# A macaron block with a mixture of experts: from every expert on every token to token rows sorted by expert

**Trace summary.** One profiled execution on the slowest core, in us unless ns is written; L12 is line 12 of the kernel. 1 busy time (PEld: TensorE's weight loads), 2 busy tenths in 40 slices (PEclk: granted clock), 3 DMA queues, 4 the chain that ended last, 5 costly groups with the idle time before them and its releaser, 6 DMA issues.

```text
span 569.1 us, 13780 instructions
## 1 busy us (share of the span) xinstructions
PE 532.5 (94%) x4032; PEld 497.8 (87%) x4032; DVE 428.6 (75%) x1402; ACT 289.9 (51%) x882; POOL 169.0 (30%) x184
## 2 busy tenths in 40 slices
PE   2999999999999978799799998988999999999997
PEld 2999999999898867588678877768999999999997
DVE  5967767767977767989998998864776776777673
ACT  4544444444446474666476675333444444444443
POOL 5621222000110215369558659850000000000000
PEclk9999999999999988899999999986999999999999
DMA  8800000000000000000000000000000000000000
GB/s 257 263 2 2 1 0 1 0 0 0 1 2 1 1 1 1 0 2 2 0 2 1 1 2 2 1 0 2 11 10 12 18 9 9 18 9 9 11 20 20
DMA packets 11578, 10.01 MB, mean 18 GB/s; under 512 B 2192, under 2 KB 11536, under 8 KB 11536
## 3 DMA queue, kind: packets, MB, share of 16 engines
q1 hardware_dynamic: 11104, 9.35, 5.2%
q10 hardware_dynamic: 432, 0.14, 0.1%
HBM read 7.38 MB, written 2.10 MB: 17 GB/s over the span
## 4 chain that ended last, share of the span: by engine, by line
PE 78%; DVE 13%; issue 4%; ACT 2%; DMA 1%; SPq 1%; DVEq 1%; ACTq 0%
PE bank L1125 21%; PE bank L1127 20%; PE bank L1126 20%; PE bank L1154 5%; PE bank L1322 4%; DVE M L963 3%; PE bank L1337 1%; PE bank L1313 1%; PE bank L1135 1%; DVE dtq L888 1%; DVE gxn L852 1%; DVE bc L933 1%; PE bank L1306 1%; DMA x<-u_dram 1%; DVE xc L933 1%
## 5 line engine op out<-in xcount | busy, mean ns | idle before, releaser
L458 ACT ACTIVATE M<-bank,prob 128x128 f32<-128x128 f32 x256 | 94.2, 368 | 153.1 <-PE bank L1127 136.3
L1125 PE MATMUL bank<-w1h,turned_hi 128*128 128x256 f32 (+1 forms) x576 | 168.2, 292 | 2.3 <-DVE w1l L711 2.3
L1127 PE MATMUL bank<-w1h,turned_lo 128*128 128x256 f32 (+1 forms) x576 | 164.6, 286 | 0.0
L1126 PE MATMUL bank<-w1l,turned_hi 128*128 128x256 f32 (+1 forms) x576 | 162.7, 282 | 0.0
L746 DVE SCALAR_TENSOR_TENSOR M<-bank,prob,M 128x128 f32<-128x128 f32 x256 | 89.4, 349 | 75.8 <-ACT M L458 74.3
L1125 PEld LDWEIGHTS bank<-w1h,turned_hi 128*128 128x128 f32 x576 | 110.7, 192 | 4.1 <-DVE turned_lo L733 2.2
L1126 PEld LDWEIGHTS bank<-w1l,turned_hi 128*128 128x128 f32 x576 | 110.7, 192 | 0.2
L1127 PEld LDWEIGHTS bank<-w1h,turned_lo 128*128 128x128 f32 x576 | 110.3, 191 | 0.0
L1125 PE MATMUL bank<-w2h,turned_hi 128*128 128x256 f32 x288 | 105.2, 365 | 2.1 <-DVE turned_lo L751 2.0
L305 POOL TENSOR_TENSOR rstd<-ve,half_neg 128x1 f32<-128x1 f32 x32 | 18.0, 563 | 262.2 <-DVE ve L721 262.2
L1154 PE MATMUL bank<-ident,M 128*128 128x128 f32 x288 | 78.8, 274 | 4.3 <-DVE turned_lo L751 2.4
(11 more groups left out here) (155 smaller groups left out, 1007.6 us busy)
## 6 DMA issues: line engine op xcount, KB each, us to landing
out_dram<-x SPq DMA_DIRECT2D x16, 128.0 KB, 1.7
x<-u_dram SPq DMA_DIRECT2D x3, 512.0 KB, 5.5
xc<-wg_up_dram SPq DMA_DIRECT2D x4, 256.0 KB, 4.5
zs<-wg_up_dram SPq DMA_DIRECT2D x4, 256.0 KB, 5.0
xc<-w_in_t_dram SPq DMA_DIRECT2D x3, 264.0 KB, 6.7
xc<-w_down_dram SPq DMA_DIRECT2D x4, 128.0 KB, 4.9
zs<-w_down_dram SPq DMA_DIRECT2D x4, 128.0 KB, 5.4
x<-u_dram SPq DMA_DIRECT2D x1, 384.0 KB, 4.5
```

Source lines behind the costliest of these rows:

```text
L458: act.activation(sil[:, r % 3, :], bank[1 + r % 3][:, 0:I], ACT.Silu, scale=prob[:, s, e:e + 1]).then_inc(F.silu, 1)
L1125: pe.matmul(out_ap, lhs[0], rhs[0], start=first, stop=False)
L1126: pe.matmul(out_ap, lhs[0], rhs[1], start=False, stop=False)
L1127: return pe.matmul(out_ap, lhs[1], rhs[0], start=False, stop=last)
```

**Starting point.**

| stretch of the span, us | stage | PE busy, us | ACT busy, us | DVE busy, us | POOL busy, us |
|---|---|---|---|---|---|
| 20 to 195 | first feed-forward | 171.47 | 86.84 | 131.42 | 31.13 |
| 195 to 380 | state-space | 168.20 | 107.16 | 159.13 | 113.82 |
| 380 to 569 | second feed-forward | 182.85 | 86.47 | 125.53 | 10.87 |

**Task.**

```python
def block(x):                                 # 2048 tokens x 256, 8 sequences of 256
    x = x + 0.5 * ffn(layernorm(x))           # the same ffn weights twice
    x = x + ssd(layernorm(x))                 # in-projection, conv, silu, chunked scan, gate, rmsnorm, out-projection
    x = x + 0.5 * ffn(layernorm(x))
    return x

def ffn(x):                                   # D = 256, I = 128, 8 experts, top 2
    shared = silu(x @ shared_gate_w) * (x @ shared_up_w) @ shared_down_w
    logits = x @ router_w
    top_val, top_idx = top_k(logits, 2)
    probs = zeros_like(logits).at[arange(T)[:, None], top_idx].set(sigmoid(top_val))
    xin = probs.T[:, :, None] * x[None]       # zero for an expert that a token did not choose
    gate, up = split(einsum('etd,edf->etf', xin, gate_up_w), 2, axis=-1)
    expert_out = einsum('eti,eid->etd', silu(gate) * up, down_w)
    return shared + expert_out.sum(axis=0)
```

**Patch.** Rows sorted by expert.

Each feed-forward stage now has two phases.

- The routing phase goes over the 16 tiles. It makes the shared expert, the router's logits and the two best experts of each token. From counts by matmul it works out a place for each of the token's two rows. ACT scales the normalised row by its share, and POOL scatters it by an indirect DMA (one for each tile and choice, 32 in all) to `slots_in` in DRAM, sorted by expert.
- The block phase goes over 39 blocks of 128 rows, each of one expert (16 x 2 full ones and up to 7 more for the remainders). SP loads a block at a row number read from SBUF, PE transposes and multiplies it with that expert's weights at a column read from SBUF, and SP stores the 128x256 result to `slots_out`.

POOL then gathers the results by indirect DMAs that add into `x` (32 in each feed-forward stage). All products of the feed-forward stages are one native float32 matmul in place of three float32r ones, and their weights are no longer split. The state-space stage keeps its products, but its first ones now come after the block phase, and the gathers of the first stage stand in POOL's program before and within the state-space stage.

The diff, cut to its core:

```diff
+    NB = TOP * T + E - 1
+    CAP = (T + 1) * P
+    SPARE = NB - TOP * T
...
+    slots_in = nc.dram_tensor("slots_in", (E * CAP + SPARE * P, D), F32).ap()
+    slots_out = nc.dram_tensor("slots_out", (NB * P, D), F32).ap()
...
+        wsh = sb("wsh", [P, KD, CG + E])
+        w1 = sb("w1", [P, KD, E * CG])
+        w2 = sb("w2", [P, (1 + E) * D])
...
+            def blocks(F):
+                def load(b):
+                    at = sp.value_load(of_row[0:1, b:b + 1], min_val=0, max_val=E * CAP + (SPARE - 1) * P)
+                    if b >= 4:
+                        sp.wait_ge(B.xT, nb_(F, b - 3))
+                    sp.dma_start(xg[:, b % 4, :], slots_in[bass.ds(at, P), :]).then_inc(loads(F, b, 0)[0], 16)
+                def store(b):
+                    sp.wait_ge(*out_signal(F, b))
+                    sp.dma_start(slots_out[b * P:(b + 1) * P, :], yo[:, b % 4, :]).then_inc(stores(F, b, 0)[0], 16)
+                sp.wait_ge(F.blk, 1)
+                if F is FFN[0]:
+                    sp.wait_ge(cleared, 16 * (E + SPARE))
+                for s in range(2):
+                    sp.wait_ge(*sent(F, s, NG // 2))
+                for b in range(4):
+                    load(b)
+                for b in range(NB):
+                    store(b)
+                    if b + 4 < NB:
+                        load(b + 4)
+            blocks(FFN[0])
+            blocks(FFN[1])
...
+            def scatter(F, g):
+                pool.wait_ge(F.pos, g + 1)
+                for j in range(G):
+                    t = G * g + j
+                    for c in range(TOP):
+                        pool.wait_ge(F.sc, TOP * t + c + 1)
+                        pool.indirect_dma_start(out=slots_in, out_offset=bass.IndirectOffsetOnAxis(ap=pos[:, t, c:c + 1], axis=0),
+                                                in_=rows[g % 2][:, c, j, :], in_offset=None).then_inc(sent(F, g, 0)[0], 16)
+            def gather(F, g):
+                if g == 0:
+                    pool.wait_ge(F.back, 1)
+                    for b in range(4):
+                        pool.wait_ge(*stores(F, b, len(range(b, NB, 4))))
+                for c in range(TOP):
+                    for t in range(G * g, G * g + G):
+                        if c or g >= 2:
+                            pool.wait_ge(*combined(F, t, c))
+                        if c == 0:
+                            pool.wait_ge(F.added, t + 1)
+                        pool.indirect_dma_start(out=x[:, t, :], out_offset=None, in_=slots_out,
+                                                in_offset=bass.IndirectOffsetOnAxis(ap=back[:, t, c:c + 1], axis=0),
+                                                compute_op=ALU.add).then_inc(combined(F, t, 0)[0], 16)
...
+            root(FFN[0], 0)
+            root(FFN[0], 1)
+            for g in range(NG):
+                if g + 2 < NG:
+                    root(FFN[0], g + 2)
+                scatter(FFN[0], g)
+            for c in range(len(chunks)):
+                split_late(c)
+            gather(FFN[0], 0)
+            group_root(0)
+            gather(FFN[0], 1)
+            group_root(1)
...
+                if n == -2:
+                    gather(FFN[0], 2)
+                if n == 1:
+                    gather(FFN[0], 3)
...
+            root(FFN[1], 0)
+            root(FFN[1], 1)
+            for g in range(NG):
+                if g + 2 < NG:
+                    root(FFN[1], g + 2)
+                scatter(FFN[1], g)
+            for g in range(NG):
+                gather(FFN[1], g)
...
+            def scale_rows(F, t):
+                g, j = divmod(t, G)
+                act.wait_ge(F.prob, g + 1)
+                act.wait_ge(F.xn, t + 1)
+                if g >= 2:
+                    act.wait_ge(*sent(F, g, g // 2))
+                for c in range(TOP):
+                    act.activation(rows[g % 2][:, c, j, :], xn[:, t % RX, :], ACT.Copy,
+                                   scale=pr[:, g % 2, j, c:c + 1]).then_inc(F.sc, 1)
+            def route_phase(F):
+                for i in range(T + 7):
+                    of_tile(lambda t: x_copy(F, t), i)
+                    of_tile(lambda t: silu(F, t), i - 1)
+                    of_tile(lambda t: h_copy(F, t), i - 2)
+                    g, j = divmod(i - 6, G)
+                    if j == 0:
+                        of_group(lambda g: tanh(F, g), g, first=0)
+                    of_tile(lambda t: scale_rows(F, t), i - 7)
...
+            def b_out(F, b):
+                act.wait_ge(B.down, nb_(F, b + 1))
+                if b >= 4:
+                    act.wait_ge(*stores(F, b, b // 4))
+                act.activation(yo[:, b % 4, :], bank[5 + b % 2][:, 0:D], ACT.Copy, scale=0.5).then_inc(B.out_a, 1)
...
+            def route_phase(F, ready):
+                tile_stats(F, 0, ready)
+                for i in range(T + 6):
+                    if i % G == 1 and i // G + 1 < NG:
+                        tile_stats(F, i // G + 1, ready)
+                    of_tile(lambda t: normal(F, t), i)
+                    of_tile(lambda t: hidden(F, t), i - 2)
+                    of_tile(lambda t: add_shared(F, t), i - 4)
+                    g, j = divmod(i - 6, G)
+                    if j == 0:
+                        of_group(lambda g: route(F, g), g, first=0)
+                    if j == 2:
+                        of_group(lambda g: places(F, g), g, first=0)
+                blocks_of(F)
...
+            def gate_up(F, t):
+                pe.wait_ge(F.xcp, t + 1)
+                if t == 0:
+                    pe.wait_ge(sh_in, 48)
+                if t >= 2:
+                    pe.wait_ge(F.hid, t - 1)
+                    pe.wait_ge(F.lg, t - 1)
                 for k in range(KD):
-                    ins = product(bank[1 + r % 3][:, 0:n], (xTh[:, s, k, :], xTl[:, s, k, :]),
-                                  (w1h[:, k, c0:c0 + n], w1l[:, k, c0:c0 + n]), k == 0, k == KD - 1)
-                ins.then_inc(F.gate_up, 1)
...
+                    ins = pe.matmul(bank[1 + t % 2][:, 0:CG + E], xa[:, t % 2, k, :], wsh[:, k, :], start=k == 0, stop=k == KD - 1)
+                ins.then_inc(F.gu, 1)
...
+            def route_phase(F):
+                for i in range(T + 5):
+                    of_tile(lambda t: x_turn(F, t), i)
+                    of_tile(lambda t: gate_up(F, t), i - 1)
+                    of_tile(lambda t: h_turn(F, t), i - 2)
+                    of_tile(lambda t: down(F, t), i - 3)
+                    g, j = divmod(i - 7, G)
+                    if j == 0:
+                        of_group(lambda g: rank(F, g), g, first=0)
+                count_all(F)
...
+            def b_turn(F, b):
+                pe.wait_ge(*loads(F, b, b // 4 + 1))
+                if b >= 2:
+                    pe.wait_ge(B.hi, nb_(F, b - 1))
+                for k in range(KD):
+                    ins = pe.transpose(bank[7 - 4 * (b % 2)][:, k * P:(k + 1) * P], xg[:, b % 4, k * P:(k + 1) * P], ident[:])
+                ins.then_inc(B.xT, 1)
+            def b_gate_up(F, b, v):
+                pe.wait_ge(B.hi, nb_(F, b + 1))
+                if b >= 2:
+                    pe.wait_ge(B.hid, nb_(F, b - 1))
+                for k in range(KD):
+                    ins = pe.matmul(bank[1 + b % 2][:, 0:CG], xa[:, b % 2, k, :], w1[:, k, bass.ds(v, CG)], start=k == 0,
+                                    stop=k == KD - 1)
+                ins.then_inc(B.gu, 1)
+            def b_h_turn(F, b):
+                pe.wait_ge(B.hid, nb_(F, b + 1))
+                if b >= 2:
+                    pe.wait_ge(B.hcp, nb_(F, b - 1))
+                pe.transpose(bank[4 * (b % 2)][:, 0:P], hid[:, b % 2, :], ident[:]).then_inc(B.hT, 1)
+            def b_down(F, b, v):
+                pe.wait_ge(B.hcp, nb_(F, b + 1))
+                if b >= 2:
+                    pe.wait_ge(*out_signal(F, b - 2))
+                pe.matmul(bank[5 + b % 2][:, 0:D], hTa[:, b % 2, :], w2[:, bass.ds(v + D, D)], start=True, stop=True).then_inc(B.down, 1)
+            def block_phase(F):
+                pe.wait_ge(F.blk, 1)
+                at = {b: pe.value_load(of_weight[0:1, b:b + 1], min_val=0, max_val=(E - 1) * CG) for b in range(4)}
+                if F is FFN[0]:
+                    pe.wait_ge(w1_in, 16 * E)
+                    pe.wait_ge(w2_in, 16)
+                for i in range(NB + 3):
+                    of_block_no(lambda b: b_turn(F, b), i)
+                    of_block_no(lambda b: b_gate_up(F, b, at[b]), i - 1)
+                    of_block_no(lambda b: b_h_turn(F, b), i - 2)
+                    of_block_no(lambda b: b_down(F, b, at[b]), i - 3)
+                    if i + 4 < NB:
+                        at[i + 4] = pe.value_load(of_weight[0:1, i + 4:i + 5], min_val=0, max_val=(E - 1) * CG)
...
+            route_phase(FFN[0])
+            block_phase(FFN[0])
+            pe.wait_ge(const_done, 19)
+            pe.wait_ge(late_split, 2 * len(chunks))
+            for pair in range(2):
```

(245 more changed lines are left out.)

653 lines of the change are left out of this document (194 added, 459 removed).

**Estimate beforehand.** The prediction took a round trip per block, not TensorE, to bound the block phases: 2 x (207 blocks + 68 routing) + 54 gathers + 220 state-space + 5 start = 829 us, taken as 815, 8 times in 10 between 700 and 920.

**Effect.** Run time went up by 72.1%.

The changed kernel takes 991.49 us at the median (989.49 to 992.82, 4 runs) against 575.57 us (572.36 to 577.54, 4 runs): a ratio of 1.7207, 95% interval 1.7136 to 1.7278. The profiled execution has a span of 987.8 us against 569.1.

A forecast was written before the change was run, and what follows sets the result against it.

The forecast's parts named there:

- TensorE will not set the block phase, because four buffers give no lead: Block phase: the load of block b+4 follows the store of block b, so each block pays a round trip.
- each block takes 5.3 us: Block phase: TensorE, eviction, load, issues, row-number read and semaphores sum to 5.3 us a block, 207 us for 39 blocks.
- TensorE's 1.9 us: Block phase: three native products of about 0.5 us and three transposes hold TensorE about 1.9 us a block.
- one native float32 product of 256 columns takes 0.5 us: Expert products in blocks: about 0.5 us each, from 1.00 us for a native float32 matmul with 512 columns.
- 32 gathers at 1.3 us are 42 us at the end: End of the kernel: 32 gathers on the path, estimated 1.3 us each, 42 us.
- the state-space stage takes 220 us, and the gathers before it 12: State-space stage: 185 us grow by about 35, from lost overlap and gathers in POOL's order; 12 us of gathers precede it.
- routing takes 68 us, and the start 5: Each routing phase: 16 tiles with filling, placing and last scatters take 68 us; the kernel's start adds 5 us.
- blocks would run at 1.9 us, and the kernel take about 550 us, if loads landed early: Alternative case: block phases of 76 us, some gather overlap, about 550 us; faster by over 1% had chance 0.05.
- the sum, 829 us: Whole kernel: block phases, routing, gathers, state-space stage and start added to 829 us, from which 815 was taken.

**Why the time rose, and where the prediction was wrong.**

**The main cause** is the order of SyncE's program in the block phase. The load of block b+4 stands behind the store of block b, which waits for b's down product, and TensorE makes that last in the iteration before the one that needs block b+4. So a block of 128 rows pays a closed ring of store, load, products and eviction, 6.9 us, with no other ring beside it. The first four loads of a phase go out ahead, and 35 such rings in each of two phases are about 482 us of the 512.5 us that the two block phases take. With only the load put ahead of the store, both block phases fell to 117 us each and the kernel from 991 to 709 us. That is 282 of the 416 us that the change cost; the faster clock that came with the shorter waits, 0.92 in both phases, is in it.

**That TensorE will not set the block phase, because four buffers give no lead: right.** In the chain of waits one block went from store to load to transpose to products to eviction to the next store without a gap, and TensorE waited about 254 us for loads between blocks.

**That each block takes 5.3 us: wrong in one term, TensorE's 1.9 us.** The sum was TensorE 1.9, eviction 0.4, load 1.7, issues and the read of the row number 1.3. In one block of the changed kernel these measured 3.25, 0.45, 2.14 and 1.07 us, 6.91 in all. TensorE's term is the step that failed, too low by 1.35 us a block; the load's was too low by 0.4, and the others nearly right. TensorE's term was priced at the full clock, from a stage where TensorE worked nearly all the time, and used for a stage where it waits 3.6 of 6.9 us. The granted clock in the block phases was 0.75 and 0.64, bursts and waits together. Gate and up took 1.71 us in a block, against 0.90 us once four matmuls with unused results in each wait had brought the clock to 0.92 or above; the first is the 1.2 GHz level, the second the 2.4 GHz level. With that filling alone the kernel took 903 us, 88 us less, and most blocks took 5.4 to 5.6 us, nearly the predicted 5.3. The Trainium skill, page "TensorE: Matmul & The Clock Gate", section "HAM oscillation — how this bites in real kernels", describes matmul bursts that begin cold again, at the lower level, after each wait for a DMA; the trace agrees, with 0.61 granted over 3.5 us with one burst.

**That one native float32 product of 256 columns takes 0.5 us: right at the full clock** (0.45 us, half of the 0.90 for gate and up; 0.85 us at the lower level), against 0.36 us for the three float32r products it replaces. The Trainium skill, page "FP8 and Floating Point Precision", section "TensorE Precision Notes", gives true float32 four passes; 0.45 against 0.12 us for one float32r product agrees.

**That 32 gathers at 1.3 us are 42 us at the end: too low.** No row stood behind the 1.3 us. POOL is busy 1.55 us with each and starts the next after 1.85 us; the end, with the last output stores, took 67.3 us.

**That the state-space stage takes 220 us, and the gathers before it 12: too low.** Together they took 266.5 us. Of the additional cost, the gathers are about 34 us: with the loads ahead of the stores, leaving all gathers out brought this stretch from 267.5 to 233 us, and the kernel from 709 to 615 us. So the stage was above 220 us even without them.

**That routing takes 68 us, and the start 5: right** in sum (79 us with the start, and 62.5).

**That blocks would run at 1.9 us, and the kernel take about 550 us, if loads landed early: not reached.** With the load ahead of its store a phase took 3.0 us a block and the kernel 709 us. A longer lead was not run.

So the forecast, 815 us and at most 920, named the right mechanism and was too low by 176 us. By stages, the two block phases took 512.5 us in place of 414 (98 us more), the state-space stretch 266.5 in place of 232 (34), the end 67.3 in place of 42 (25), and routing with the start 141.5 in place of 141. Another 14 us are the step from the sum, 829 us, down to 815, and 4 us lie between the profile and the median. TensorE's clock is most of the first part: with its waits filled, the two block phases were about 76 us shorter.

Of the 416 us of the change, the runs tell apart 282 for the order of loads and stores (which has the clock in it), 95 for the gathers, and 39 that stay when both are gone. By the profiles, what stays sits in the state-space stretch, 233 against 185 us, while the feed-forward stages then take 191 and 189 us against 195 and 189. That the first products of the state-space stage no longer overlap the last tiles of the feed-forward stage fits this, but no run isolated it. So even with early loads and no gathers the sorted rows did not beat the dense kernel, 615 against 576 us.

**What to carry to other kernels.**

Count the lead of a load in the program order of the queue that issues it: the wait in front of it, for work of which block, and how many iterations before its use; a ring of four buffers says nothing about that. Where a stage will wait inside every iteration, price its matmuls at the lower clock level (1.71 us here for gate and up, against 0.90), and look for the waiting first: when most of it went, the granted clock rose from 0.75 and 0.64 to 0.92. Before sorting rows to save matmuls, add up the indirect DMAs per tile that it brings, by their spacing on POOL (1.85 us here for each adding gather).

**What the runs showed of the hardware.**

- The granted clock answered to useless work: with four matmuls with unused results in each wait it rose from 0.75 and 0.64 to 0.93 and 0.92, and TensorE did its block in 1.91 in place of 3.25 us. In the first block phase of the changed kernel the low level fell on the bursts: all but the first read 0.55 to 0.57, and the waits between them 0.91 to 0.94. In parts of the second phase both read 0.50, as from 880 to 916 us. One burst of the first phase, in a window a little longer than it, and the wait behind it:

```profile
256.00:259.50 3.50, 3.06 (x9) 2.10 (x9) 0.69 (x2) 0.87 (x3) 0.00 (x0) 0.61 0.00 0
259.50:262.70 3.20, 0.00 (x0) 0.00 (x0) 0.03 (x1) 0.00 (x0) 0.00 (x0) 0.91 0.28 82
```

- An indirect gather that adds into SBUF is dearer than a plain indirect scatter of the same 128 rows of 1 KB: POOL was busy 1.55 against 0.97 us, and it landed after 3.8 against 2.4 us. The two differ in direction as well as in the adding, and no run tells which of them costs the time. The Trainium skill, page "DMA: Bandwidth & Descriptors", section "Anatomy of one DMA — SWDGE (gpsimd) path", fits a DMA from POOL as 2.0 us plus its bytes over 436 GB/s, an estimate of 2.3 us for 128 KB; the scatter agrees, and the adding gather does not.
